# Attention kernel with four residual layers: GpSimd only gathers, keys are projected ahead of values, keys are transposed by batches

### What does this kernel compute?

```python
# layers 0 and 2: a 32x32 matrix per batch, picked by an index, mixes the tokens of a batch
w = weights[subjects]; out = jnp.einsum('bct,bcd->bdt', x, w)
# layer 1: attention over a paged cache, window of 128 keys behind each of 32 new tokens
q = jnp.einsum('btd,od->bto', x, Wq)      # 8 heads of 32; k, v: 4 heads of 32
q = _rms(q, q_norm_scale); k = _rms(k, k_norm_scale)
q = _rope(q, pos); k = _rope(k, pos)      # pos = kv_lens[b] + t
blk = jnp.take_along_axis(block_tables, pos // BLOCK, axis=1)
k_blocks = k_blocks.at[blk, :, off, :].set(k...); v_blocks = v_blocks.at[blk, :, off, :].set(v...)
k_all = k_blocks[block_tables]...; v_all = v_blocks[block_tables]...
p = jax.nn.softmax(where(allowed, qg @ k_all * SCALE, -inf)); o = p @ v_all; return o @ Wo.T
# layer 3: x @ W.T plus a rank-16 adapter per batch
H + (xa @ B_b) * s_b
```

### Which lines change?

Every edit is inside `program` and the constants that it reads. GpSimd loses the masks of the attention, two products of `rope(1)` and one of two index gathers (`table`); it gathers all eight `load_quads` before the first overlay, and in between adds one to the diagonal of the gathered layer 2 weights. The masks are made on DVE, two tiles ahead of the loop and six inside iteration 0. The k columns are projected for all tiles first, then the v columns, then q, and v is copied from PSUM straight into `kvn`. The first part of DVE's overlay-index work stands between the first stages of `rope(0)` and `rope(1)`, the rest after `rope(1)`. The residual of layer 2 is no longer a second matmul. `keys(n)` makes 20 transposes of 32 rows in place of 5 of 128, stands earlier in the loop, and its result is copied once. The 36 ones-matmuls ahead of `keys(0)` become 16 ahead of the first q transposes, 20 in iteration 0 and 8 in iteration 1. The diff, cut to its core:

```diff
-        KT = sb("KT", [P, 2, NCH, P])
+        KT = sb("KT", [P, 2, BPT, WQ])
...
-            sp.wait_ge(S["w2g"], 16)
+            sp.wait_ge(S["w2i"], 1)
             sp.dma_start(w2_b, w2r[:, :]).then_inc(S["w2s"], 16)
             sp.wait_ge(S["w2s"], 16)
-            sp.dma_start(w2c[:, :, :], w2_b.rearrange("(i b) (c d) -> (b c) i d", i=NT, c=T)).then_inc(S["w2l"], 16)
-            for k in range(BPT):
-                sp.dma_start(w2d[32 * k:32 * k + 32, :, :],
-                             w2_b.rearrange("(m k) (c d) -> k c m d", k=2, c=T)[k // HPG]).then_inc(S["w2dl"], 16)
+            w2_of = w2_b.rearrange("(m h k) (c d) -> h k c m d", h=2, k=2, c=T)
+            for b in range(BPT):
+                for k in range(2):
+                    sp.dma_start(w2d[32 * b:32 * b + 32, :, :].rearrange("p (m k) d -> p k m d", k=2)[:, k, :, :],
+                                 w2_of[b // HPG, k]).then_inc(S["w2dl"], 16)
             sp.wait_ge(S["msd"], 3)
             for half in range(2):
                 sp.wait_ge(S["rot"], half + 1)
-                sp.wait_ge(S["ve"], half + 1)
+                sp.wait_ge(S["ve"], HT * (half + 1))
...
             gather(tw[:, :], table12, it[:, 0:1], S["tw"])
-            gather(wc[:, :], table, it[:, 1:2], S["wcol"])
             pool.wait_ge(S["i0"], 1)
             for i in range(NT):
                 load_w0(i)
             gather(w2r[:, :], w2, I("condb")[0:B], S["w2g"])
             pool.wait_ge(S["bi"], 1)
             gather(bnd[:, :], kv, bidx[:, 0:1], S["bndg"])
-            raw, _rot, _y, tc, tsn, cc, ss, _inv, _sq = rope_operands(1)
-            pool.wait_ge(S["ccs"], 1)
-            pool.wait_ge(S["kve"], NT)
-            nc.gpsimd.tensor_tensor(tc, raw, cc, ALU.mult).then_inc(S["half"], 1)
-            nc.gpsimd.tensor_tensor(tsn, raw, ss, ALU.mult).then_inc(S["half"], 1)
             pool.wait_ge(S["qi"], 1)
-            for i in range(4):
+            load_quads(0)
+            pool.wait_ge(S["w2g"], 16)
+            nc.gpsimd.tensor_scalar(over(w2r[:, :], 0, (T + 1, T)), over(w2r[:, :], 0, (T + 1, T)), 1.0, None, ALU.add)\
+                .then_inc(S["w2i"], 1)
+            for i in range(1, NT):
                 load_quads(i)
-            pool.wait_ge(S["lo"], 1)
-            d4 = fa[:, 0:NT]
-            for i in range(NT):
-                nc.gpsimd.tensor_scalar(mask[:, i, 0:NJ * T], C("r"), lo[:, 1, i:i + 1], BIG, ALU.is_lt, ALU.mult)\
-                    .then_inc(S["mask"], 1)
-            nc.gpsimd.tensor_copy(mask[:, :, NJ * T:], C("ownm").unsqueeze(1).broadcast_to([P, NT, T]))\
-                .then_inc(S["mask"], 1)
-            pool.wait_ge(S["mask"], NT + 1)
-            nc.gpsimd.tensor_scalar(mask[:, :, NJ * T - 1], d4, 0.0, BIG, ALU.is_equal, ALU.mult)\
-                .then_inc(S["mask"], 1)
-            for j in range(2):
-                nc.gpsimd.tensor_tensor(mask[:, :, T * j], mask[:, :, T * j], keep[:, j, :], ALU.mult)\
-                    .then_inc(S["mask"], 1)
             pool.wait_ge(S["oi"], 1)
             pool.wait_ge(S["kvs"], 48)
             for i in range(NT):
                 overlay(i)
-                if i + 4 < NT:
-                    load_quads(i + 4)
...
-            def kv_out(i):
-                act.wait_ge(S["kvp"], i + 1)
-                acopy(kvr[:, i, :], ps[4 + i % 2][:, 0:256]).then_inc(S["kve"], 1)
-
-            def v_out(half):
-                act.wait_ge(S["kve"], HT * (half + 1))
-                acopy(kvn[:, half_of(half), VAT:].rearrange("p i (g e) -> p i g e", e=E_)[:, :, :, 0:HD],
-                      kvr[:, half_of(half), VAT:].rearrange("p i (g d) -> p i g d", d=HD)).then_inc(S["ve"], 1)
+            def k_out(i):
+                act.wait_ge(S["kp"], i + 1)
+                acopy(kvr[:, i, 0:VAT], ps[4 + i % 2][:, 0:VAT]).then_inc(S["kve"], 1)
+
+            def v_out(i):
+                act.wait_ge(S["vp"], i + 1)
+                if i == 0:
+                    act.wait_ge(S["msd"], 3)
+                acopy(kvn[:, i, VAT:].rearrange("p (g e) -> p g e", e=E_)[:, :, 0:HD],
+                      ps[4 + i % 2][:, VAT:256].rearrange("p (g d) -> p g d", d=HD)).then_inc(S["ve"], 1)
...
             x0T_out(0)
             for i in range(1, NT):
                 x0T_out(i)
-                kv_out(i - 1)
+                k_out(i - 1)
                 if i == HT:
                     squares(0)
-                    v_out(0)
-                if i == HT + 2:
-                    root(0)
-            kv_out(NT - 1)
+            k_out(NT - 1)
             squares(1)
-            v_out(1)
-            for i in range(HT):
+            for i in range(NT):
+                v_out(i)
+            root(1)
+            for i in range(NT):
                 q_out(i)
-                if i == 1:
-                    root(1)
-            squares(2)
-            act.wait_ge(S["w2l"], 16)
+                if i == HT - 1:
+                    squares(2)
+            squares(3)
+            act.wait_ge(S["w2dl"], 128)
             act.wait_ge(S["msd"], 2)
-            for c in range(BPT):
-                rows = slice(32 * c, 32 * c + 32)
-                acopy(w2bd[rows, :, rows], w2c[rows, :, :]).then_inc(S["w2bd"], 1)
-            for i in range(HT, NT):
-                q_out(i)
-            squares(3)
+            for b in range(BPT):
+                rows = slice(32 * b, 32 * b + 32)
+                acopy(w2bd[rows, :, rows],
+                      w2d[rows, :, :].rearrange("p (i k) t -> p i k t", k=2)[:, :, b % 2, :]).then_inc(S["w2bd"], 1)
...
+            link(v.tensor_tensor(wsel[:, 0, :], twf[:, 7:7 + NW], twf[:, 8:8 + NW], ALU.subtract))
+            link(v.scalar_tensor_tensor(out=wsel[:, 1, :], in0=wsel[:, 0, :], scalar=last_in_block,
+                                        in1=twf[:, 8:8 + NW], op0=ALU.mult, op1=ALU.add))
+            v.tensor_tensor(dw[:, :, :], wsel[:, 1, :].unsqueeze(2).broadcast_to([P, NW, B]),
+                            C("seld").unsqueeze(1).broadcast_to([P, NW, B]), ALU.mult).then_inc(S["dg"], 1)
...
+            tables(2)
...
-            rope(0)
-            rope(1, (0,))
-            dve.wait_ge(S["half"], 2)
-            rope(1, (3, 4, 5))
-
+            rope(0, (1, 2, 3, 0))
...
+            rope(1, (0, 1, 2, 3, 4))
+            rope(0, (5,))
+            rope(1, (5,))
...
+            tables(0)
             rope(2)
-            dve.wait_ge(S["w2dl"], 64)
-            v.tensor_tensor(w2d[:, :, :], w2d[:, :, :], C("i32").unsqueeze(1).broadcast_to([P, NT * 2, T]), ALU.add)\
-                .then_inc(S["w2d"], 1)
+
+            def masks(tiles):
+                count = tiles.stop - tiles.start
+                for i in range(tiles.start, tiles.stop):
+                    v.tensor_scalar(mask[:, i, 0:NJ * T], C("r"), lo[:, 1, i:i + 1], BIG, ALU.is_lt, ALU.mult)
+                link(v.tensor_copy(mask[:, tiles, NJ * T:], C("ownm").unsqueeze(1).broadcast_to([P, count, T])))
+                link(v.tensor_scalar(mask[:, tiles, NJ * T - 1], d4[:, tiles], 0.0, BIG, ALU.is_equal, ALU.mult))
+                for j in range(2):
+                    v.tensor_tensor(mask[:, tiles, T * j], mask[:, tiles, T * j], keep[:, j, tiles], ALU.mult)\
+                        .then_inc(S["mask"], 1)
+
+            masks(slice(0, 2))
...
+                    minima(n)
                 if n == 0:
-                    rope(3, (1, 2))
+                    rope(3, (1,))
+                if n == 1:
+                    rope(3, (3,))
                 if n < NT:
-                    transposes(0)
+                    transposes(n, 0)
                 if m >= 0:
-                    dve.wait_ge(S["x2p"], m + 1)
-                    if m >= 2:
-                        dve.wait_ge(S["yp"], m - 1)
-                    v.tensor_tensor(x2T[:, m % 2, :, :].rearrange("p a b -> p (a b)"), ps[X_BANK][:, 0:256],
-                                    x2a[:, m, :, :].rearrange("p a b -> p (a b)"), ALU.add).then_inc(S["x2d"], 1)
+                    x2_added(m)
                 if n < NT:
-                    transposes(1)
+                    transposes(n, 1)
+                if m >= 0:
+                    adapters_masked(m)
                 if n == 0:
-                    rope(3, (3, 4, 5))
+                    rope(3, (2,))
+                    masks(slice(2, NT))
+                    v.tensor_scalar(m3[:, :], I("adapt"), C("aid"), fd[:, 64:65], ALU.is_equal, ALU.mult)
+                if n == 1:
+                    rope(3, (4, 5))
+                    dve.wait_ge(S["w3"], 16)
+                    for c in range(2):
+                        ins = v.tensor_tensor(w3_sb[:, c, c * P:(c + 1) * P], w3_sb[:, c, c * P:(c + 1) * P], ident,
+                                              ALU.add)
+                    link(ins)
                 if 1 <= n <= NT:
-                    dve.wait_ge(S["ob"], 2 * n)
...
             for i in range(NT):
-                if i == 0:
-                    pe.wait_ge(S["dg"], 2)
```

(136 more changed lines are left out.)

213 lines of the change are left out of this document (106 added, 107 removed).

### Where does the old version spend its time?

One profiled execution on the slowest core, in us unless ns is written; L12 is line 12 of the kernel. 1 busy time (PEld: TensorE's weight loads), 2 busy tenths in 40 slices (PEclk: granted clock), 3 DMA queues, 4 the chain that ended last, 5 costly groups with the idle time before them and its releaser, 6 DMA issues.

```text
span 146.4 us, 5540 instructions
## 1 busy us (share of the span) xinstructions
PE 121.5 (83%) x2390; PEld 103.7 (71%) x2390; DVE 85.3 (58%) x305; ACT 62.0 (42%) x163; POOL 74.6 (51%) x79
## 2 busy tenths in 40 slices
PE   7534999994699998238978999999999999999872
PEld 7524698873498997126955997887869697878761
DVE  3798845679899600699952541754829193750210
ACT  3050255569666702591703603625446373611111
POOL 5577740097999778777787777877600000000000
PEclk9995599999999999955555557999999999999999
DMA  4922144357892005142333410312020000101011
GB/s 121 374 79 56 38 102 77 59 186 169 306 383 86 3 17 173 43 115 86 76 129 62 146 43 18 89 22 86 15 77 4 14 26 7 40 4 40 0 40 36
DMA packets 11128, 12.62 MB, mean 86 GB/s; under 512 B 5448, under 2 KB 8914, under 8 KB 11104
## 3 DMA queue, kind: packets, MB, share of 16 engines
q0 software_dynamic: 3488, 6.74, 16.6%
q1 hardware_dynamic: 7328, 4.97, 11.2%
q10 hardware_dynamic: 288, 0.56, 1.1%
HBM read 13.53 MB, written 2.38 MB: 109 GB/s over the span
## 4 chain that ended last, share of the span: by engine, by line
PE 60%; POOL 14%; issue 9%; DVE 6%; DMA 5%; ACT 4%; POOLq 0%; SPq 0%; DVEq 0%
PE pp L825 17%; POOL kvw L253 7%; PE pp L809 7%; PE pp L849 7%; POOL mask L289 5%; PE pp L692 5%; PE pp L864 5%; PE pp L837 4%; PE pp L856 4%; DMA cst<-consts 3%; ACT KT L307 3%; PE pp L797 3%; PE pp L686 3%; DMA kvw<-kv_tok,oidx 2%; PE pp L772 1%
## 5 line engine op out<-in xcount | busy, mean ns | idle before, releaser
L253 POOL DMA_INDIRECT kvw<-kv_tok,oidx x40 | 40.5, 1011 | 12.0 <-issue 12.0
L621 DVE CUSTOM_DVE_ANT_0 sm<-pp,mask 128x160 f32<-128x160 f32 x64 | 16.3, 320 | 29.3 <-PE pp L809 19.6
L406 ACT ACTIVATE pr<-sm,mn 128x160 f32<-128x160 f32 x64 | 21.9, 417 | 15.0 <-DVE mn L621 15.0
L825 PE MATMUL pp<-kvw,PT 32*64 32x33 f32 x1280 | 25.6, 237 | 0.0
L825 PEld LDWEIGHTS pp<-kvw,PT 32*64 32x64 f32 x1280 | 23.9, 155 | 2.4 <-issue 0.9
L307 ACT ACTIVATE KT<-pp 128x128 f32<-128x128 f32 (+1 forms) x16 | 7.0, 437 | 28.3 <-PE pp L793 26.6
L692 PE MATMUL pp<-wqkv_sb,x0T 128*128 128x256 f32 x64 | 16.4, 399 | 2.0 <-ACT q L307 2.0
L692 PEld LDWEIGHTS pp<-wqkv_sb,x0T 128*128 128x128 f32 x64 | 11.9, 199 | 4.3 <-ACT q L307 3.0
L809 PE MATMUL pp<-KT,qT 32*32 32x160 f32 x512 | 11.1, 346 | 3.3 <-ACT KT L307 3.3
L704 PE MATMUL pp<-ones 128*128 128x128 f32 x98 | 12.8, 297 | 1.0 <-DVE ones L437 1.0
L630 DVE STREAM_TRANSPOSE PT<-pr 128x640 f32<-128x640 f32 x16 | 13.4, 839 | 0.6 <-ACT pr L406 0.4
(11 more groups left out here) (163 smaller groups left out, 198.1 us busy)
## 6 DMA issues: line engine op xcount, KB each, us to landing
kv_tok<-kvn SPq DMA_DIRECT2D x2, 520.0 KB, 6.1
xs<-x SPq DMA_DIRECT2D x2, 512.0 KB, 5.9
out<-res SPq DMA_DIRECT2D x8, 128.0 KB, 1.7
kvw<-kv_tok,oidx POOLq DMA_INDIRECT x40, 2.9
wqkv_sb<-wqkv ACTq DMA_DIRECT2D x1, 512.0 KB, 3.9
w_sb<-w SPq DMA_DIRECT2D x1, 384.0 KB, 10.3
cst<-consts SPq DMA_DIRECT2D x1, 302.5 KB, 4.4
w2d<-w_b SPq DMA_DIRECT2D x4, 64.0 KB, 2.4
```

The costliest lines, as they stand in the source:

```text
L253: pool.indirect_dma_start(out=dst, out_offset=None, in_=src, in_offset=bass.IndirectOffsetOnAxis(ap=idx, axis=0), **kw).then_inc(s, 16)
L406: nc.scalar.activation(pr[:, h // HPG, :, h % HPG, :], sm[:, h, :].rearrange("p (c s) -> p c s", s=T), ACT.Exp, bias=mn[:, n % 2, h:h + 1] ...
L621: v.tensor_tensor_reduce(out=sm[:, h, :], in0=ps[h // HPG][:, WQ * (h % HPG):WQ * (h % HPG) + WQ], in1=mask[:, n, :], scale=1.0, scalar=FA ...
L825: last = mm(ps[O_BANK + b // 2][half:half + 64, E_ * g:E_ * g + E_], PT[rows, n % 2, g, c, :], kvw[rows, n, c, at:at + E_], start=(c == 0) ...
```

### How long did it take before?

| | before |
|---|---|
| time, median of 3 runs (lowest, highest) | 149.45 us (148.28, 149.57) |
| the profiled execution: its time, its span | 148.28 us, 146.4 us |
| busy PE, DVE, ACT, POOL (share of the span) | 83%, 58%, 42%, 51% |
| mean granted TensorE clock | 0.883 |
| chain of waits: PE, POOL, issue, DVE, DMA, ACT | 60%, 14%, 9%, 6%, 5%, 4% |

### What happened to the run time?

The edit saved 4.6% of the run time.

The changed kernel took 143.92 us (141.88 to 145.13, 4 runs) against 149.31 us before (148.28 to 149.57, 4 runs). The ratio is 0.9544, 95% interval 0.9452 to 0.9636: faster. That ratio leaves out two of the four runs, 145.10 and 145.13 us at a mean clock of 0.928; the others, 142.74 and 141.88 us, had 0.952 and 0.963.

A forecast was written before the change was run, and what follows sets the result against it. The prediction took the loop's start to hang on GpSimd, kept busy by masks before the first overlay, with DVE and a half-granted clock behind. Gains of 6 + 4 = 10 us gave 139 us, range 132 to 145.

The forecast's parts named there:

- the start: Beginning of the attention loop: forecast to end at 69 to 70 us in place of 75.5, 6 us gained.
- The first overlay: GpSimd's first overlay gather: forecast at about 40 us in place of 48.01, 8 us earlier, without masks and rope products.
- the stores of the new rows: Sending of the new rows ahead of the first overlay: the second store was estimated to leave near 32 us.
- The first minima: DVE's first minima in the loop's start: forecast at about 51 us, against 59.84 before.
- My 18.7 for this stretch: From the first minima to the end of the start: 15.7 us as before plus 3 us of added DVE work.
- DVE's extra work: Six more masks, the adapter mask and w3 on DVE between first minima and the start's end: about 3 us.
- The clock: TensorE's clock in the iteration behind the start: probably falls again, but earlier; 4 of the 6 us counted as gained.
- The full-clock iterations: Loop iterations of 8.30 us: hiding the key copy saves about 0.2 us, which twenty small transposes give back.
- the twenty small transposes: Key transposes in the full-clock iterations: forecast to give back the about 0.2 us saved by hiding the key copy.
- Layer 2's residual: Dropping layer 2's residual matmuls: forecast to lie off the path, with no gain counted.

### Why was the prediction right, and where it was not?

I forecast a faster kernel, 139 us in a range of 132 to 145. It took 143.92 against 149.31 us. The direction and the range hold, but the gain was about half of the 10 us that I had summed. The step that failed is the start: I counted 6 us there, and it gave 1.9.

The main cause of the gain is TensorE's clock in one iteration of the attention loop, the one that starts with tile 2's scores. It took 13.53 us at half clock before and 8.43 us at full clock after, 5.1 of the 5.6 us between the two profiled executions. Two runs bear it out. The changed kernel with only the key transposes put back to the end of the iteration took 158.13 us, and in its profiled run (159.12 us) that iteration took 14.7 us and the next 13.9, both at half clock. The old kernel with nothing but 36 more ones-matmuls in TensorE's two gaps had that iteration at 8.59 us, 5 us shorter, with all of GpSimd's work in place. Its time was 150.51 us against 149.55 all the same, since new stalls behind that iteration cost more than it gave: the clock explains the iteration, and it becomes a gain only where the rest stays as it was.

**The first overlay, forecast for 40 us.** I took GpSimd as the bound and let the stores of the new rows leave near 32 us. Taking the masks away did free GpSimd, so that it idled 12.52 us, but the overlay started at 43.11: the last store left at 34.90, against 34.62 before. SyncE issued eight small loads of layer 2's weights from 24.11 to 32.82 us, while DVE had the keys ready at 29.8; before, five loads had taken 3.1 us of its queue. I had followed neither this queue nor the DMA engines behind it. The latter weigh more: all eight gathers of old rows now run between 19 and 31 us, in place of from 32 us on, and the DMA engines are full from 24 to 42 us. In the variant with the keys at the end of the iteration the last store left 1.16 us earlier, at 33.74, and the overlay still came at 43.07. Which of the transfers holds the stores up was not isolated. With the masks put back on GpSimd the overlay started at 44.17 and the median rose to 146.44 us; in the old kernel the masks moved to DVE alone gave 148.23 against 149.26 us. So relieving GpSimd of the masks is worth about 1 us there and 1.4 (fastest runs) to 2.5 us (medians) here, though in the old kernel it brought the first overlay from 48.01 to 43.39 us.

**The start, forecast to end at 69 to 70 us in place of 75.5.** The first minima came at 56.64 and not near 51. Beside the late overlay, 16 ones-matmuls held the q transposes up to 51.4 us though q was ready at 48.2, and ScalarE made the key copy wait behind a square root and a table load to 54.94. From there to tile 2's scores it took 19.0 us, against 17.7 before. My 18.7 for this stretch is close by luck. It ran to the start of tile 2's keys, 2.0 us ahead of the scores in the old kernel, and these keys have moved forward. DVE's extra work was sized rightly, 2.3 us for masks and 0.5 us for w3 against my 3, but DVE did not bind throughout: it stood idle for 2.50 us, because 20 ones-matmuls, a term that I had not counted, took 6.85 us and held tile 1's scores up to 66.4 us, where they had started before (66.37). Without the ones-matmuls in the loop the stretch took 17.2 us. Tile 2's scores started 1.9 us earlier than before.

**The clock, counted at 4 us.** It gave 5.1. That it falls again and recovers earlier is what happened: half from 58 us, full from about 64. I gave no reason for the recovery, so that this term came out near is partly luck. The runs show two things that it hangs on. The keys of the next tile now stand ahead of TensorE's wait for DVE, so that the gap before tile 2's scores is 1.3 us; with the keys at the end it was 2.13 us for DVE and 0.81 us more for the key copy, and the clock fell. And ones-matmuls fill iteration 0. Without them the kernel took 142 us in two runs and 152 us in two, and in a run of 142.37 us the clock rose only inside tile 2's iteration. They look like an insurance and not like the gain. Neither is a guarantee: with the masks back on GpSimd, and both the early keys and the ones-matmuls kept, the iteration began at half clock in a run of 147.98 us and took 9.26 us. The Trainium skill, "TensorE: Matmul & The Clock Gate", section "HAM oscillation — how this bites in real kernels", describes a loop whose matmuls start at the lower clock behind each wait. The traces here agree with it for the fall: TensorE was busy 1.27 of the 4 us up to 56 us, and the clock read 0.50 from 58.

**The full-clock iterations, counted as even.** They take 8.4 us and took 8.25, and the part behind tile 3's scores lost 1.4 us. I expected the twenty small transposes to give back what hiding the key copy saves. The transposes are cheaper than the five large ones, 0.44 against 0.56 us. Hiding the copy saves little because the last output matmul, 0.45 us, used to run under it and now stands alone at 0.63; with the keys put back an iteration took 8.52. The rest went into the scores (1.24 to 1.35 against 1.18 us) and the products with the values (2.72 to 2.75 against 2.60), whose cause was not isolated.

**Layer 2's residual, taken as off the path.** It was off it in the old kernel: the products of layer 2 ended at 47.3 us, and the q transposes behind them waited for DVE until 47.8. In the changed kernel the chain of waits runs through the loads of layer 2's weights. Their late landing kept TensorE idle 6.69 us up to 40.63, the clock read 0.50 from 38 to 42 us, and the products end at 48.1 us, though the projections ended 5 us earlier.

### What carries over to other kernels?

Before counting an engine's relief as a gain, follow the semaphore that it waits for next: here GpSimd's freed time became idle time in front of stores that landed late while the DMA engines were full. Where the granted clock reads 0.5, compute the stretch at full clock first; moving useful matmuls ahead of a wait kept one iteration at 8.4 us in place of 13.5, more than the 1.9 us by which the whole start got shorter. Matmuls that only fill a gap pay where the work behind the gap is TensorE's; where another engine binds they buy nothing, and they can cost time in their place (1.8 us in the start here) and later.

### What did the runs show of the hardware?

- A fully busy TensorE can stay at half clock for long. In the changed kernel with the keys at the end of the iteration it was busy 4.00 of every 4 us from 80 to 104 us, at a granted clock of 0.50 all along, and rose only then. The work was mostly scores and products in 32-row tiles, with 128x128 matmuls between. In the changed kernel the clock rose during 128x128 matmuls on ones, from 0.50 (58.8 to 62.0 us) to 0.76 (62.0 to 66.4). The Trainium skill, "TensorE: Matmul & The Clock Gate", section "What's actually happening", says that the gate is set "based on how busy the PE has been recently"; the busy share of the trace does not show that measure here. Whether the form of the matmuls is what counts was not isolated.
- One binary can have two outcomes 9 us apart: 141.74 and 142.37 against 151.54 and 151.99 us, at mean clocks of 0.90 and 0.82 to 0.84.
- Extra matmuls can make later matmuls stall. With 36 more in the loop's start of the old kernel, TensorE idled 3.8 us in nine pieces from 90 us on, at places about 128 matmuls and 128 weight loads apart. The changed kernel, with 28 in the same part of the loop, has no such stall.
- Eight 32 KB loads occupied SyncE's queue for 8.71 us and landed in 7.7 us (median), while four of 64 KB before took 2.72 us to issue and landed in 2.4. GpSimd's gathers of old rows ran beside the eight, with the DMA engines busy for 0.94 of the time from 20.0 to 33.9 us; before, that share was 0.42. Whether the count of the loads or the traffic beside them made the difference was not isolated.
- A store that is issued earlier into full DMA engines need not land earlier: issued at 34.90 and at 33.74 us, the last store of new rows let the first overlay start at 43.11 and at 43.07.
